# A fused hybrid block on one core: the operations of three engines in a new fixed order, and attention keys stored without padding

## What was changed

The orders of TensorE, VectorE and ScalarE in `step` are written anew. The scan's inputs `u(n)` and read-outs `y(n)` become single entries of TensorE's list, and VectorE's scan goes by single steps instead of pairs. ScalarE does the copies for the MLP, its first GELU and the copy of y at the end of a chunk. The loads of the tokens are issued at the sixth of a chunk's sixteen load points instead of its start. The keys are stored without padding: two heads share 32 key rows (2 groups instead of 4), and the queries keep zeros in the rows of the other head, with the order of heads arranged to match in wv and wo. The scale of the norm before the MLP is multiplied into m_w1 and its bias into m_b1 during set-up, and that norm is one pass per tile. The diff, cut:

```diff
-    feature_eps = np.where(p % PADH < DH, KERNEL_EPS, 0.0).astype(np.float32)[:, None]
+    feature_eps = np.where(p[:, None] % PADH // DH == np.arange(PADH // DH)[None, :], KERNEL_EPS, 0.0).astype(np.float32)
...
-            chunk_loads(0, True)
-            tokens_free(0)
+            chunk_loads(0, True, False)
             chunk_loads(1, True)
             with looped(sp, 2, CHUNKS - 1) as i:
-                tokens_free(i - 1)
                 chunk_loads(i, True)
                 finish(i - 2)
-            tokens_free(CHUNKS - 2)
             chunk_loads(CHUNKS - 1, False)
...
-            def chunk_loads(i, more):
-                load_tokens(sp, i)
+            def chunk_loads(i, more, earlier=True):
                 for u in range(UNITS_U if more else UNITS_U - GROUPS_U):
+                    if u == TOKENS_AT:
+                        if earlier:
+                            tokens_free(i - 1)
+                        load_tokens(sp, i)
...
+            act.wait_ge(mlp_bias_made.sem, 1)
+            for k in range(KD):
+                act.activation(g["m_w1"][:, k, :], g["m_w1"][:, k, :], ACT.Copy, scale=g["ln2_s"][:, k:k + 1]).then_inc(mlp_scaled.sem, 1)
+            act.wait_ge(mlp_scaled.sem, KD)
+            act.wait_ge(mlp_bias_set.sem, 1)
...
+            def copy_hi(c, k):
+
+                if c is None:
+                    return
+                if k == T_FFN2:
+                    act.wait_ge(tcopied[k].sem, tcopied[k].after(c, 1))
+                    act.activation(late_fT_parts[:, HI].rearrange("p k q -> p (k q)"), late_turn[:].rearrange("p k q -> p (k q)"),
                                    ACT.Copy).then_inc(tcopied_hi[k].sem, 1)
...
+            def step(i, c, late):
+
+                gelu(late, 1)
+                gelu(late, 2)
+                gelu(late, 3)
+                copy_set(c, T_FFN1)
+                copy_hi(c, T_FFN1)
+                relu(c, 0, 0)
+                relu(c, 0, 1)
+                copy_comb(c, 0)
+                relu(c, 0, 2)
+                copy_set(late, T_FFN2)
+                relu(c, 0, 3)
+                relu(c, 0, 4)
+                relu(c, 0, 5)
+                copy_hi(late, T_FFN2)
+                relu(c, 0, 6)
+                relu(c, 0, 7)
+                copy_comb(late, 1)
+                relu(late, 1, 0)
+                relu(late, 1, 1)
+                relu(late, 1, 2)
+                relu(late, 1, 3)
                 copy_set(c, T_ATT)
...
+                copy_v(c)
+                relu(late, 1, 4)
+                copy_k(c)
+                relu(late, 1, 5)
+                relu(late, 1, 6)
...
+                relu(late, 1, 7)
+                copy_set(c, T_MLP)
+                copy_hi(c, T_MLP)
+                gelu(c, 0)
+                copy_y(i)
+                spread_kv(c)
+
...
-                def turn_k(tile):
-                    for gr in range(GROUPS):
-                        last = pe.transpose(TB[:, gr * P:(gr + 1) * P], kT[:, gr, tile * P:(tile + 1) * P], ident[:])
...
+                def turn_k():
+                    for tile in range(TILES):
+                        for gr in range(KGROUPS):
+                            at = (tile * KGROUPS + gr) * P
+                            last = pe.transpose(TB[:, at:at + P], kT[:, gr, tile * P:(tile + 1) * P], ident[:])
                     last.then_inc(k_tposed.sem, 1)
...
-                                    last = pe.matmul(SB[hh][CT * bb:CT * (bb + 1), at:at + CT], kT[head, gr, tok], qT[head, gr, tok],
+                                    last = pe.matmul(SB[hh][CT * bb:CT * (bb + 1), at:at + CT], kT[head, gr % KGROUPS, tok], qT[head, gr, tok],
...
+                u(0)
+                u(1)
+                turn_y()
+                mlp_second(0)
+                mamba()
                 mlp_first(late, 1)
-                if late is not None:
-                    pe.wait_ge(acc_done[1].sem, acc_done[1].after(late, 0))
-                if c is not None:
-
-                    pe.wait_ge(y_copied.sem, y_copied.after(c, 1))
-                    transposes(turn, TB).then_inc(y_tposed.sem, 1)
-                scan(1)
-                mlp_second(0)
-                if c is not None:
-
-                    pe.wait_ge(y_gated.sem, y_gated.after(c, KD * TILES))
-                    for tile in range(TILES):
-                        for k in range(KD):
-                            last = pe.matmul(OB[0][:, tile * D:(tile + 1) * D],
-                                             z_t[:, k, 2 * tile:2 * tile + 2, :], g["out_w"][:, k, :],
-                                             start=(k == 0), stop=(k == KD - 1))
-                    last.then_inc(mamba_out.sem, 1)
+                u(2)
                 mlp_first(late, 2)
                 mlp_second(1)
-                scan(1)
+                u(3)
                 mlp_first(late, 3)
                 mlp_second(2)
-                if c is not None:
-
-                    tpose_set(c, T_FFN1, xf_done[0])
-                scan(1)
+                u(4)
                 mlp_second(3)
...
+                u(5)
+                tpose_set(c, T_FFN1, xf_done[0])
+                y(0)
+                gate(c, 0)
+                if late is None:
+                    pe.wait_ge(weights_lo.sem, len(SPLIT))
+                first_layer(c, 0, 0)
+                u(6)
+                first_layer(c, 0, 1)
+                if_both(x3_done, late, 1)
+                second_layer(c, 0, 0)
+                turn_comb(c, 0)
+                first_layer(c, 0, 2)
+                bias(c, 0)
+                second_layer(c, 0, 1)
+                if_both(acc_set[0], c, 1)
+                tpose_set(late, T_FFN2, xf_done[1])
+                u(7)
+                second_layer(c, 0, 2)
+                first_layer(c, 0, 3)
+                u(8)
+                gate(late, 1)
+                first_layer(c, 0, 4)
+                second_layer(c, 0, 3)
+                u(9)
+                first_layer(c, 0, 5)
+                second_layer(c, 0, 4)
+                u(10)
+                first_layer(c, 0, 6)
+                y(1)
+                second_layer(c, 0, 5)
+                u(11)
+                second_layer(c, 0, 6)
+                first_layer(c, 0, 7)
+                u(12)
+                if_both(relued[0], c, F // P * (E - 1))
+                first_layer(late, 1, 0)
+                turn_comb(late, 1)
...
+                second_layer(late, 1, 2)
+                if_both(acc_set[1], late, 1)
                 tpose_set(c, T_ATT, xl_done)
-                scan(1)
-                late_second(3)
+                u(17)
+                first_layer(late, 1, 4)
+                if_both(relued[1], late, F // P * 2)
                 pe.wait_ge(tcopied[T_ATT].sem, tcopied[T_ATT].after(c, 1))
                 features(g["wk"], 0, k_made)
-                scan(1)
+                u(18)
+                second_layer(late, 1, 3)
+                u(19)
+                values()
+                u(20)
+                pe.wait_ge(kT_done.sem, kT_done.after(c, 1))
+                features(g["wq"], 0, q_made)
+                pe.wait_ge(v_copied.sem, v_copied.after(c, TILES))
+                turn_k()
+                u(21)
                 if late is not None:
                     pe.wait_ge(acc_done[1].sem, acc_done[1].after(late, TILES * 3))
-                features(g["wk"], 1, k_made)
...
+                second_layer(late, 1, 4)
+                u(22)
+                u(23)
+                pe.wait_ge(qT_done.sem, qT_done.after(c, 2))
                 pe.wait_ge(k_copied.sem, k_copied.after(c, 1))
-                turn_k(1)
-                scan(1)
-                pe.wait_ge(qT_done.sem, qT_done.after(c, 2))
-                pe.wait_ge(k_copied.sem, k_copied.after(c, TILES))
-                if late is not None:
-                    pe.wait_ge(acc_done[1].sem, acc_done[1].after(late, TILES * 5))
+                if_both(acc_done[1], late, TILES * 5)
                 scores()
-                late_first(5)
-                scan(1)
+                u(24)
+                first_layer(late, 1, 5)
+                y(4)
                 pe.wait_ge(masked.sem, masked.after(c, 3))
                 pe.wait_ge(kv_set.sem, kv_set.after(c, 0))
                 from_states()
+                if_both(masked, c, 1)
+                second_layer(late, 1, 5)
+                u(25)
                 wait_apart(masked, masked.after(c, GH))
                 from_chunk(0)
-                late_second(5)
-                scan(1)
+                u(26)
+                first_layer(late, 1, 6)
+                u(27)
                 from_chunk(1).then_inc(num_made.sem, 1)
+                y(5)
                 new_states(0).then_inc(kv_half.sem, 1)
-                late_first(6)
-                scan(1)
+                tpose_set(c, T_WO, at_done, HB[1])
+                u(28)
                 wait_apart(kv_half, kv_half.after(c, 1))
```

(202 more changed lines are left out.)

429 lines of the change are left out of this document (173 added, 256 removed).

## The computation

```python
# layer 1, per step t:  s is 4 x 256 x 32
s = jnp.clip(s * A + b_t[:, None, :] * x_t[:, :, None], -10.0, 10.0)
y = jnp.sum(c_t[:, None, :] * s, axis=-1)
# layers 2 and 4
topk_s, topk_i = jax.lax.top_k(xf @ gate_w + gate_b, 2)
h = jnp.maximum(jnp.einsum('nd,edh->neh', xf, w1) + b1, 0.0)
out = jnp.einsum('ne,ned->nd', comb, jnp.einsum('neh,ehd->ned', h, w2) + b2)
# layer 3: 16 heads of 16
phi_q = jax.nn.relu(q) + 0.001; phi_k = jax.nn.relu(k) + 0.001
kv = jnp.cumsum(jnp.einsum('bshm,bshd->bshmd', phi_k, v), axis=1)
num = jnp.einsum('bshm,bshmd->bshd', phi_q, kv)
den = jnp.einsum('bshm,bshm->bsh', phi_q, jnp.cumsum(phi_k, axis=1))
x = (num / den[..., None]) @ wo + inputs
y = layer_norm(x, ln2_scale, ln2_bias)
out = x + gelu(y @ w1 + b1) @ w2 + b2
```

## Where the time went without the edit

| | |
|---|---|
| time, median of 3 runs | 2313.54 us (2308.51 to 2318.12) |
| the profiled execution | 2318.22 us, span 2316.4 us |
| TensorE matmul | 1998.9 us busy, 86% |
| TensorE weight load | 1666.0 us, 72% |
| VectorE | 1715.8 us, 74% |
| ScalarE | 516.6 us, 22% |
| GpSimd | 260.9 us, 11% |
| chain of work that ended last | TensorE 54%, VectorE 19%, issue 9%, DMA queue 7% |
| transposes of the last norm (L1010, late_turn) in two successive chunks | start at 1377.57 and 1505.89 us |

### Profiler output for the unedited kernel

One profiled execution on the slowest core, in us unless ns is written; L12 is line 12 of the kernel. 1 busy time (PEld: TensorE's weight loads), 2 busy tenths in 40 slices (PEclk: granted clock), 3 DMA queues, 4 the chain that ended last, 5 costly groups with the idle time before them and its releaser, 6 DMA issues.

```text
span 2316.4 us, 59053 instructions
## 1 busy us (share of the span) xinstructions
PE 1998.9 (86%) x18400; PEld 1666.0 (72%) x18400; DVE 1715.8 (74%) x6417; ACT 516.6 (22%) x1078; POOL 260.9 (11%) x337
## 2 busy tenths in 40 slices
PE   7855788989898988989898989889898989899897
PEld 4432566878787877868787778778687877688786
DVE  4539777878787888778787878887887878787542
ACT  3330112122222222121212222221222122221221
POOL 0012002010101110010101110010101011100110
PEclk9865788999999999989998989999999999998998
DMA  7741100000000001000100101010001001010000
GB/s 254 222 119 31 30 12 22 14 25 12 19 23 12 25 12 30 12 26 14 27 12 15 26 11 26 12 30 12 25 13 29 12 12 30 11 27 7 6 2 10
DMA packets 100872, 73.51 MB, mean 32 GB/s; under 512 B 64488, under 2 KB 94448, under 8 KB 99568
## 3 DMA queue, kind: packets, MB, share of 16 engines
q1 hardware_dynamic: 100592, 69.91, 10.7%
HBM read 46.26 MB, written 23.59 MB: 30 GB/s over the span
## 4 chain that ended last, share of the span: by engine, by line
PE 54%; DVE 19%; issue 9%; SPq 7%; POOL 1%; DMA 1%; DVEq 1%; ACT 1%; POOLq 0%
PE bank L1068 17%; PE bank L1055 12%; DVE decayed_state L1390 6%; PE bank L1132 5%; DVE state L1400 4%; PE bank L974 4%; PE bank L989 3%; PE bank L1169 3%; PE bank L1010 2%; SPq L706 2%; SPq L724 1%; SPq L715 1%; PE bank L1202 1%; SPq L723 1%; SPq L722 1%
## 5 line engine op out<-in xcount | busy, mean ns | idle before, releaser
L1390 DVE TENSOR_TENSOR decayed_state<-state,decay 128x128 f32<-128x128 f32 x2048 | 567.7, 318 | 12.5 <-issue 8.7
L1400 DVE CUSTOM_DVE_ANT_0 state<-decayed_state,bank 128x128 f32<-128x128 f32 x2048 | 501.2, 285 | 61.5 <-PE bank L974 29.8
L1068 PE MATMUL bank<-f_w_sb,hs_whole 128*128 128x256 f32 x2048 | 510.1, 393 | 4.1 <-ACT hs_whole L879 4.1
L1068 PEld LDWEIGHTS bank<-f_w_sb,hs_whole 128*128 128x128 f32 x2048 | 382.5, 196 | 72.2 <-ACT hs_whole L879 21.7
L879 ACT ACTIVATE hs_whole<-bank,f_b_sb 128x256 f32<-128x256 f32 x512 | 214.7, 470 | 938.7 <-PE bank L1055 938.7
L974 PE MATMUL bank<-xrows,brows 128*128 128x256 f32 x1024 | 258.2, 345 | 87.1 <-DVE state L1400 53.4
L974 PEld LDWEIGHTS bank<-xrows,brows 128*128 128x128 f32 x1024 | 180.2, 212 | 130.4 <-issue 68.1
L1487 DVE SCALAR_TENSOR_TENSOR x<-bank,comb,x 128x256 f32<-128x256 f32 x256 | 111.8, 478 | 131.4 <-PE bank L1068 130.9
L989 PE MATMUL bank<-state,cblk 128*32 128x256 f32 x2048 | 156.4, 428 | 54.7 <-DVE state L1400 49.3
L1487 DVE SCALAR_TENSOR_TENSOR res<-bank,comb,res 128x256 f32<-128x256 f32 x256 | 112.1, 479 | 122.5 <-PE bank L1068 121.1
L801 POOL TENSOR_TENSOR m_ve<-m_mv,m_eps 128x2 f32<-128x2 f32 x96 | 19.2, 200 | 1539.8 <-DVE m_mv L1424 1539.8
(11 more groups left out here) (148 smaller groups left out, 2550.9 us busy)
## 6 DMA issues: line engine op xcount, KB each, us to landing
xrows<-xs_dram SPq DMA_DIRECT2D x512, 32.0 KB
brows<-bs_dram SPq DMA_DIRECT2D x1024, 2.0 KB
xt<-in_x SPq DMA_DIRECT2D x4, 1024.0 KB, 7.9
xn_dram<-xn SPq DMA_DIRECT2D x4, 1024.0 KB, 5.3
z_dram<-zT SPq DMA_DIRECT2D x4, 1024.0 KB, 4.1
f_w_sb<-in_f_w SPq DMA_DIRECT2D x2, 2048.0 KB
xs_dram<-xhi SPq DMA_DIRECT2D x4, 1024.0 KB, 4.6
xs_dram<-xlo SPq DMA_DIRECT2D x4, 1024.0 KB, 7.5
```

The source lines that it names most:

```text
L1068: last = pe.matmul(bank_[:, tile * D:(tile + 1) * D], hs_whole[:, slot, m, tile * P:(tile + 1) * P], w(m), start=(m == 0 and tile == 0 and ...
L1390: dve.tensor_tensor(decayed_state[:, part], state[:, (s - 1) % RING, part], decay[:, part], ALU.mult).then_inc(decayed.sem, 1)
L1400: dve._custom_dve(add_sat, out=state[:, s % RING, part], in0=decayed_state[:, part], in1=U[n % 2][:, s % 2 * D + h * HALF:s % 2 * D + (h + ...
```

## Timing with the edit

Run time went down by 10.0%.

| | before | after |
|---|---|---|
| time, median | 2315.42 us (2308.51 to 2318.12) | 2081.57 us (2081.39 to 2085.1) |
| ratio after / before | | 0.8998, 95% interval 0.8975 to 0.9022 |
| profiled execution, span | 2316.4 us | 2079.7 us |

The kernel is 234 us faster, ten per cent, 2.7 times what was forecast.

What follows compares the result with a forecast made beforehand. It took TensorE and its hand-overs with VectorE to bound the loop. Work (2.5 us) and waits (4.4 us) gave 6.9 us per chunk, 97 us over about 14 chunks: 2313 - 97 + 10 = 2226 us, range 2165 to 2290.

Steps and rivals of the forecast that it cites:

- the term for the waits: In each chunk, 45% of 9.8 us of TensorE waits and slow matmuls was to go: 4.4 us.
- three waits at the boundary of a chunk: TensorE idle 3.74 us before the last norm's transposes, 3.21 before the last read-out, 1.18 for a brows load near the start.
- 1.6 us of slow matmuls: Eight matmuls behind the wait before the last norm's transposes took 3.53 us, where the same eight took 1.89 shortly before.
- the share: 45% of the 9.8 us per chunk was taken, since VectorE stays at about 78% and its new order can open waits.
- 14 chunks: The saving of 6.9 us per chunk was multiplied by about 14 full chunks, giving 97 us.
- The saving of the padding: Halved key projection (1.9 us) and key transposes (0.6 us) were to save 2.5 us of TensorE time per chunk.
- The place of the token loads: Near the chunk's start, a brows load delayed by the token loads cost 1.18 us; moving those loads was to help.
- The folded norm: VectorE loses two of four passes of the last norm, shortening it before its transposes; no separate size given.
- The set-up: Before the loop, the scan waits for the folded bias and TensorE's weights are scaled first: about 10 us added.

## Afterwards

### Why the prediction was wrong

**The main cause.** What made the kernel 10% faster is the new order of the operations on TensorE, VectorE and ScalarE. It took TensorE's idle time from 13.3 to 3.2 us of a chunk (127.2 us before, 111.4 after). With the new order and the keys still padded the kernel took 2129.2 us, 185 of the 234 us (the folded norm, which is in these 185, was worth 14 us in the new order with unpadded keys); with the old order and the keys unpadded it took 2335.2 us, 21 more than the 2313.8 measured beside it. The unpadded keys are worth 48 us, but only in the new order. The prediction had the sign and the kind of cause right and the size wrong: it forecast 2226 us, at best 2165, and the kernel took 2081.6.

| of a chunk, us | before | after | less |
|---|---|---|---|
| TensorE idle | 13.3 | 3.2 | 10.1 |
| TensorE busy: key projection and transposes | | | 2.5 |
| TensorE busy: the same work at a higher clock (the rest of 5.8) | | | 3.3 |
| sum, the chunk (rounded) | 127.2 | 111.4 | 15.8 |

**The step that failed: the term for the waits, 4.4 us per chunk.** The prediction listed three waits at the boundary of a chunk (3.74 us before the transposes of the norm ahead of the MLP, 3.21 us before the last read-out, 1.18 us for a load) and 1.6 us of slow matmuls, 9.8 us in all, and took 45% of it, because new waits of TensorE might open. In its place the runs showed 10.1 us of idle time less and 3.3 us of busy time less by the clock, 13.4 us per chunk. Three things were mis-sized: the share, the waits that were not listed, and the clock.

*The share.* Of the 9.8 us about 7.5 went. The first wait shrank to 0.19 us, the load's wait went, the last read-out waits 2.1 us per chunk instead of 3.3, and the eight matmuls take 1.99 us instead of 3.53. No new wait is longer than 0.6 us. The discount was not read from any row. VectorE's busy share of 78% was given as its reason, but VectorE lost its own time waiting for TensorE's expert outputs: 14.2 us per chunk before, 1.8 after, and its busy share rose to 89% of a chunk. When two engines wait for each other in turn, the idle time of the one is no sign that it limits the other.

*The waits that it left out.* TensorE also waited inside the chunk: 1.65 us for the routing weights, 1.05 for the state, 1.0 for the masks, together 3.7 us, and all of them went. This is the largest of the three, 3.7 us that the forecast put at nothing, against 3.1 for the share (7.5 less 4.4) and 1.8 for the clock (3.3 less the 1.5 counted in the 7.5). One of these waits shows why: between the routing scores and the transposes of the routing weights the old order has two experts' first layers and scan inputs, and the new one a second layer of 1.9 us besides. With these transposes moved ahead of that second layer and of one of the first layers, a wait of 1.6 us came back in each chunk and the kernel took 2111.3 us, 30 us more (four executions from 2097 to 2128 us).

*The clock.* The prediction counted 1.6 us behind one wait, and 45% of that. Over eight chunks the granted clock rose from 0.96 to 0.99, and the remaining work took 3.3 us less per chunk; with the new order and padded keys, where TensorE's work in the loop is the same as before, it took 3.4 us less. The clock's two levels are 2.4 GHz and half of that. That waits bring it down was tested in the old kernel: with unused matmuls put into two of the waits, the eight matmuls behind the first took 1.89 us instead of 3.53, and the kernel took 2302.5 us against 2313.8 in spite of 13 matmuls more per chunk. So the clock follows from the waits and is a smaller part of the gain than the waits themselves. In the old order most of the 1.6 us was not even to be had: with the fast matmuls the last read-out still came 8.94 us after the transposes (8.91 to 9.61 before), because it waits for VectorE's scan; with the new order it comes after 6.57 us. The Trainium skill, "TensorE: Matmul & The Clock Gate", Part 1, says that the default state of the clock is the throttled one and that activity releases it; the filled waits agree.

The forecast also counted 14 chunks, where 15 periods of 15.8 us make the gain.

**The saving of the padding was right as work, wrong as a term of a sum.** Eight projections and four transposes of keys less per chunk were put at 2.5 us, over 14 chunks. In the new order padded keys cost 2.75 us per chunk, as forecast. In the old order the same cut saved nothing: TensorE waited longer at the scores, the masks, the scan inputs and the last read-out, idle 14.8 us instead of 13.3, and its clock fell from 0.96 to 0.94, so that busy time shrank by only 0.8 us of the 2.5. A group of eight matmuls behind the attention took 3.78 us instead of 1.99. The forecast added this term to that of the waits as if each stood for itself; between the two there is an interaction of 69 us (+21 us for the unpadded keys in the old order, -48 in the new one). That the work was missing is not the only difference of that kernel: the key transposes were joined into one pass as well, and the two were not separated.

**The place of the token loads was credited without ground.** The prediction counted 1.18 us of waiting for brows as a cost of the burst of token loads ahead of it, which no row showed. That wait is gone, but with the loads back at the chunk's start the new kernel took 2080.6 us, the same as 2081.6. Something else in the change removed the wait, most likely TensorE's order; that was not isolated.

**The folded norm** was counted only as a shorter way to the transposes. With the norm unfolded the new kernel took 2095.1 us, 14 us more; VectorE's extra microsecond turned into a wait of TensorE, 0.2 to 1.2 us per chunk.

**The set-up** was put at 10 us for the folded bias and the scaled weights. No run shows such a cost. The scan's first inputs start 7.4 us after ScalarE's last step of the decay factors with the fold, 6.5 us before the change and 6.6 us with the norm unfolded. So the fold costs the scan 0.8 to 0.9 us: its matmuls take 7.0 us, but they run while TensorE waits for the first brows. Over the whole execution it costs 2 us at most.

**What stays open.** Which single moves of the order gave how much was tested for one wait only; the rest is read from the list of waits, not isolated. The orders of the three engines, VectorE's single steps and ScalarE's copies were not tested one by one either. The executions of the kernel with one wait put back spread from 2097 to 2128 us with clocks from 0.951 to 0.938; why one execution falls to half clock more often than another is not settled.

### What to carry to other kernels

When two engines hand work to each other through fixed lists, add up all waits of the busiest engine over one period of the loop, not only the longest ones at its edge, and treat them as one budget that a new order can remove in large part (here 10.1 of 13.3 us). Work taken off the busiest engine is worth its time only where that engine does not wait soon afterwards: test a cut of work and a new order each by itself, since a cut alone can even cost time. Put independent work between an operation and the one that needs its answer from another engine, and count what the clock gives back as part of each wait removed, unless the next wait is for an engine that does not get faster.

### What the runs showed of the hardware that was not expected

TensorE's granted clock turned a small cut of work into a loss. In the old order with unpadded keys a chunk had 2.5 us of work less and 1.5 us more of waits, the profiled execution's mean clock was 0.911 against 0.923, and the kernel was 0.9% slower. Time at half clock accounts for spreads too. With f the share of the time at half clock, the mean clock is 1 - f/2. Of the kernel with one wait put back, the execution at 0.951 spent 2 x 0.049 x 2095.2 = 205 us at half clock, the one at 0.938 spent 2 x 0.062 x 2126.0 = 264 us. Half of the difference is 29 us, and the two differ by 30.8. For the two executions between them, at 0.946 and 0.942, the same working gives 11 and 20 us over the first, and they took 11.4 and 17.3 us more. The Trainium skill, "TensorE: Matmul & The Clock Gate", Terms, gives the penalty as the throttled time times one minus the clock's ratio, so half of it here; these executions agree.
